# Queries of a fused attention and mixture kernel: one projection per batch, or nine for groups of up to four batches

**Profiler page.** How to read it: one execution, slowest core, us unless ns; L and a number is a source line. 1 busy time by engine, 2 the same in 40 slices (tenths; PEclk the granted TensorE clock), 3 DMA queues, 4 the chain that set the end, 5 groups by cost and what they waited for, 6 DMA issues and landing times.

```text
span 810.3 us, 24665 instructions
## 1 busy us (share of the span) xinstructions
PE 737.3 (91%) x8306; PEld 636.1 (78%) x8306; DVE 548.9 (68%) x1351; ACT 511.7 (63%) x1185; POOL 400.8 (49%) x451
## 2 busy tenths in 40 slices
PE   3689699999999999989999999978889999999997
PEld 3567588878878888877878787757788898989996
DVE  2466467766776776777677676665685958677675
ACT  3355567766776766667676766565565666575663
POOL 7454455554555555455555545212454546464543
PEclk8789899999999999999999999997999999999999
DMA  5999978887988888798788988600010110101000
GB/s 149 179 180 261 193 158 182 183 192 164 187 186 160 192 176 184 175 173 195 152 191 171 189 178 165 150 12 26 6 40 2 46 37 17 53 0 52 0 27 26
DMA packets 93617, 101.48 MB, mean 125 GB/s; under 512 B 35384, under 2 KB 86912, under 8 KB 90496
## 3 DMA queue, kind: packets, MB, share of 16 engines
q1 hardware_dynamic: 93572, 100.89, 57.0%
HBM read 71.39 MB, written 29.21 MB: 124 GB/s over the span
## 4 chain that ended last, share of the span: by engine, by line
PE 63%; DVE 17%; issue 6%; DMA 5%; ACT 4%; SPq 3%; POOL 2%; ACTq 0%; DVEq 0%; POOLq 0%
PE psum L987 9%; PE psum L1101 8%; PE psum L924 7%; PE psum L1087 7%; PE psum L907 7%; PE psum L974 7%; PE psum L963 7%; DVE negmax L710 5%; DMA qs<-mrow 4%; PE psum L1015 3%; PE psum L945 3%; ACT probs L557 3%; DVE probs L866 2%; PE psum L1074 1%; PE psum L997 1%
## 5 line engine op out<-in xcount | busy, mean ns | idle before, releaser
L710 DVE TENSOR_REDUCE negmax<-psum 100x1 f32<-100x361 f32 x512 | 257.3, 528 | 115.0 <-PE psum L907 112.7
L557 ACT ACTIVATE probs<-psum 128x400 f32<-128x400 f32 x384 | 180.4, 510 | 50.6 <-PE psum L974 48.1
L907 PE MATMUL psum<-ks,qs 96*100 96x361 bf16 x512 | 164.2, 332 | 17.8 <-DVE negmax L710 11.1
L512 POOL TENSOR_TENSOR sq_lo<-sq,sq_hi 128x512 fp32r<-128x512 f32 (+2 forms) x84 | 99.0, 1180 | 110.4 <-ACT sq_hi L659 110.4
L974 PE MATMUL psum<-qs,ks 98*128 98x100 bf16 x1536 | 133.9, 209 | 16.6 <-ACT probs L557 7.7
L974 PEld LDWEIGHTS psum<-qs,ks 98*128 98x128 bf16 x1536 | 99.6, 99 | 55.7 <-ACT probs L557 25.5
L866 DVE SCALAR_TENSOR_TENSOR probs<-psum,cw,probs 128x256 f32<-128x256 f32 x200 | 83.4, 476 | 55.9 <-PE psum L1101 55.4
L654 ACT ACTIVATE probs<-psum 128x512 f32<-128x512 f32 (+2 forms) x84 | 46.4, 553 | 73.5 <-PE psum L1087 73.2
L907 PEld LDWEIGHTS psum<-ks,qs 96*100 96x100 bf16 x512 | 63.8, 125 | 35.8 <-DVE negmax L710 29.2
L1101 PE MATMUL psum<-down_hi,sq_hi 128*128 128x256 f32 x300 | 85.9, 286 | 6.3 <-DVE probs L866 2.5
L464 POOL TENSOR_TENSOR ctx_lo<-ctx_raw,ctx_hi 128x722 fp32r<-128x722 f32 x31 | 49.5, 1596 | 72.5 <-ACT ctx_hi L539 72.5
(11 more groups left out here) (129 smaller groups left out, 1732.5 us busy)
## 6 DMA issues: line engine op xcount, KB each, us to landing
kscr<-kp SPq DMA_DIRECT2D x32, 541.5 KB, 6.6
ks<-kscr SPq DMA_DIRECT2D x32, 541.5 KB, 6.8
ctx_raw<-in_ctx_t SPq DMA_DIRECT2D x32, 361.0 KB, 3.4
ks<-kscr SPq DMA_DIRECT2D x32, 361.0 KB, 7.8
qs<-qscr SPq DMA_DIRECT2D x192, 50.0 KB, 7.1
ks<-kscr SPq DMA_DIRECT2D x32, 180.5 KB, 8.8
qscr<-qp SPq DMA_DIRECT2D x32, 150.0 KB, 5.6
xl<-in_x SPq DMA_DIRECT2D x32, 100.0 KB
```

The lines of the kernel that those rows point to most:

```text
L512: nc.gpsimd.tensor_tensor(sq_lo[:, j % 3, 0:n], sq[:, j % 2, 0:n], sq_hi[:, j % 3, 0:n], ALU.subtract).then_inc(lo_ready, 1)
L557: nc.scalar.activation(probs[0:KT, i], psum[0:KT, SCORE_BANK[i % 2], 0:HPU * SQ], ACT.Exp, scale=SCALE).then_inc(exp_ready, 1)
L710: nc.vector.tensor_reduce(negmax[:, h:h + 1], psum[0:SQ, ROW_BANK[h % 2], 0:SK], axis=AX_X, op=ALU.max, negate=True).then_inc(max_ready, 1)
L907: mm(psum[0:SQ, ROW_BANK[h % 2], 0:SK], qs[0:ROWS, b.buf, h], ks[b.buf][0:ROWS, h * SK:(h + 1) * SK], start=True, stop=True).then_inc(row_ ...
```

**Starting point.**

| | before |
|---|---|
| median of 3 runs (lowest, highest) | 812.74 us (810.57, 816.42) |
| profiled execution: its time, its span | 812.14 us, 810.3 us |
| mean granted TensorE clock | 0.967 of full speed |
| TensorE busy | 737.3 us, 91% of the span |
| VectorE, ScalarE, GpSimd busy | 548.9, 511.7, 400.8 us |
| data moved | 101.48 MB, HBM read 71.39 MB, written 29.21 MB |

**Task.**

```python
x = x + tanh(g_xattn) * attention(_layernorm(x), ctx, ctx, Wq, bq, Wk, bk, Wv, bv, Wo, bo)
x = x + tanh(g_ffn) * ffn(_layernorm(x), gate_weight, gate_bias, up, down, shared_up, shared_down)

def attention(query, key, value, ...):            # B=32, Sq=100, Sk=361, E=256, H=16, D=16
    Q = (query @ Wq + bq).reshape(B, Sq, H, D).transpose(0, 2, 1, 3)
    K = (key @ Wk + bk).reshape(B, Sk, H, D).transpose(0, 2, 1, 3)
    V = (value @ Wv + bv).reshape(B, Sk, H, D).transpose(0, 2, 1, 3)
    attn = softmax(einsum('bhqd,bhkd->bhqk', Q, K) / sqrt(D))
    out = einsum('bhqk,bhkd->bhqd', attn, V)
    return out.transpose(0, 2, 1, 3).reshape(B, Sq, E) @ Wo + bo
```

**Patch.** The queries are now computed in nine groups: batch 0, batches 1 to 3, and seven groups of four batches. The first four groups (batches 0 to 11) are in a hand-ordered startup that takes the place of steps -3 to -1; the other five are in steps 0 to 4, one in each. The normalisation moves from VectorE to ScalarE, the two remainders of the split take other engines, the group's x, its transposes and remainders lie in the tiles of the phase 2 weights, and those weights are loaded at the end of step 5. Steps from 5 on have no work on Q but the reading of `qscr`. The startup loads the contexts of batches 1 and 2 and `wv` ahead of the first write of K. The diff is cut to the group functions, the startup orders of the transfers and of TensorE, and their places in a step; the other engines' startups hold the same pieces.

```diff
-K_AT, X_AT, Q_AT, SUM_AT, DIV_AT, ATT_AT, OUT_AT, KR_AT = (0, 3), 5, 7, 2, 3, 6, 8, 7
+K_AT, SUM_AT, DIV_AT, ATT_AT, OUT_AT, KR_AT = (0, 3), 2, 3, 6, 8, 7
+XT_AT, Q_AT = (4, 5), (7, 10)
 SPLIT_AT = 14
 TIMES_V_AT = {9: 0, 15: 1}
 PER_BURST = UNITS // len(TIMES_V_AT)
 FIRST_LN_AT = 12
+
+Q_GROUPS = ((0, 1), (1, 3)) + tuple((b, 4) for b in range(4, B, 4))
+NG = len(Q_GROUPS)
+QN = 4 * SQ
+NX = 5
+EARLY = 4
+STEPS_WITH_Q = NG - EARLY
...
+def chunks(g):
+
+    return -(-Q_GROUPS[g][1] // 2)
+
+
+def chunks_before(g):
+    return sum(chunks(i) for i in range(g))
+
+
+def group_of_batch(b):
+    return next(g for g, (first, n) in enumerate(Q_GROUPS) if first <= b < first + n)
...
-    qscr = nc.dram_tensor("qscr", [B, 3, E, SQ], BF16, kind="Internal").ap()
+    qscr = nc.dram_tensor("qscr", [B, 6, 128, SQ], BF16, kind="Internal").ap()
...
+        up_flat, down_flat = (v[:].rearrange("p a b -> p (a b)") for v in (up_s, down_s))
+        xq = [up_flat[0:SQ, i * 4 * E:(i + 1) * 4 * E].rearrange("p (t e) -> p t e", t=4) for i in range(3)]
+        xq += [v[0:SQ] for v in (xin_even, xn2)]
+        xnt = down_flat[:, 0:2 * CI * QN].rearrange("p (a c n) -> p a c n", a=2, c=CI)
+        qr = down_flat[:, 2 * CI * QN:(2 * CI + 2) * QN].rearrange("p (b a q) -> p b a q", b=4, a=2)
...
             loops = (B - 4) // 3 + 1
-            for s in range(-3, 3):
+            for s in range(6):
                 edge(s)
-            with eng.Fori(1, loops - 1) as k:
+            with eng.Fori(2, loops - 1) as k:
                 for c in range(3):
                     do(*(At(k, c + d) for d in (3, 2, 1, 0, -1)))
             for s in range(3 * (loops - 1), B + 1):
                 edge(s)
+
+        def q_of(s):
+
+            return EARLY + s.n if s is not None and isinstance(s.n, int) and s.n < STEPS_WITH_Q else None
+
+        def x_bank(g):
+            return 2 if g < EARLY else D2
+
+        def q_bank(g, half):
+            return (3, 4)[half] if g < EARLY else D2
...
             def load_ffn_weights():
+                sp.wait_ge(q_parts, NG)
...
+            def load_x(g):
+                first, n = Q_GROUPS[g]
+                wait(sp, xnt_mm, chunks_before(g - NX + 1) if g >= NX else 0)
+                sp.dma_start(xq[g % NX][:, 0:n], x[first * SQ:(first + n) * SQ, :].rearrange("(t p) e -> p t e", p=SQ)).then_inc(xq_in[g % NX], 16)
+
+            def write_q(g):
+                first, n = Q_GROUPS[g]
+                sp.wait_ge(q_parts, g + 1)
+                sp.dma_start(qscr[first:first + n].rearrange("b r p q -> p (b r) q"),
+                             qp[:, g % 2, 0:n].rearrange("p b r q -> p (b r) q")).then_inc(qscr_out[g % 2], 16)
...
+                    write_max(bm)
+                g = q_of(be)
+                if g is not None:
+                    write_q(g)
+                    if g + 2 < NG:
+                        load_x(g + 2)
+                if be is not None and static(be.n) and be.n == STEPS_WITH_Q:
+                    all_q_written()
+                    load_ffn_weights()
+
+
+            def startup():
+                b0, b1, b2 = (At(0, i) for i in range(3))
+                load_context(b0)
+                sp.dma_start(wk_raw, wk.rearrange("(c p) n -> p c n", p=128)).then_inc(wk_in, 16)
+                load_bias(bk_s, bk, bk_in)
+                load_x(0)
+                sp.dma_start(wq_s[:], wq.rearrange("(c p) n -> p c n", p=128)).then_inc(weights_in, 16)
+                load_bias(bq_s, bq, weights_in)
+                load_x(1)
+                load_context(b1)
+                sp.dma_start(wv_raw, wv.rearrange("(c p) n -> p c n", p=128)).then_inc(wv_in, 16)
+                load_x(2)
+                load_context(b2)
+                write_k(b0)
+                write_q(0)
+                load_parts(b0)
+                load_x(3)
+                load_ones()
+                load_consts()
+                write_k(b1)
+                write_q(1)
+                load_context(At(0, 3))
+                load_parts(b1)
+                load_x(4)
+                load_residual(b0)
+                write_k(b2)
+                write_q(2)
+                load_x(5)
+                write_max(b0)
+                write_q(3)
...
+            def q_norm(g):
+
+                p, n = g % 2, Q_GROUPS[g][1]
+                wait(gp, q_xn_ready, g - 1)
+                make_rstd(q_meanvar[:, p, 0:n, 1], q_vareps[:, p, 0:n], q_rstd[:, p, 0:n], SQ, n,
+                          q_meanvar_ready, q_vareps_ready, q_rstd_ready, g + 1)
+                nc.gpsimd.tensor_tensor(q_negmean[:, p, 0:n], q_meanvar[:, p, 0:n, 0], minus_one[0:SQ, 0:n],
+                                        ALU.mult).then_inc(q_rstd_ready, 1)
+                gp.wait_ge(q_rstd_ready, 2 * g + 2)
+                nc.gpsimd.tensor_tensor(q_shift[:, p, 0:n], q_negmean[:, p, 0:n], q_rstd[:, p, 0:n],
+                                        ALU.mult).then_inc(q_norm_ready, 1)
+
+            def q_third(g):
+                n = Q_GROUPS[g][1]
+                gp.wait_ge(q_second, g + 1)
+                nc.gpsimd.tensor_tensor(qp[:, g % 2, 0:n, 4:6], qr[:, 0:n], qp[:, g % 2, 0:n, 2:4],
+                                        ALU.subtract).then_inc(q_parts, 1)
...
+            def q_normalise(g):
+                p, n = g % 2, Q_GROUPS[g][1]
+                act.wait_ge(q_norm_ready, g + 1)
+                for t in range(n):
+                    ins = nc.scalar.activation(xq[g % NX][:, t], xq[g % NX][:, t], ACT.Identity,
+                                               bias=q_shift[:, p, t:t + 1], scale=q_rstd[:, p, t:t + 1])
+                ins.then_inc(q_xn_ready, 1)
+
+            def q_xnt(g, a):
+
+                if a >= chunks(g):
+                    return
+                n = min(2, Q_GROUPS[g][1] - 2 * a) * SQ
+                act.wait_ge(xnt_mm, chunks_before(g) + a + 1)
+                wait(act, q_mm, 2 * (g - 1))
+                nc.scalar.activation(xnt[:, g % 2, :, a * 2 * SQ:a * 2 * SQ + n],
+                                     psum[:, x_bank(g), 0:CI * 2 * SQ].rearrange("p (c q) -> p c q", c=CI)[:, :, 0:n],
+                                     ACT.Copy).then_inc(xnt_ready, 1)
+
+            def q_part1(g, half):
+                n = Q_GROUPS[g][1]
+                act.wait_ge(q_mm, 2 * g + half + 1)
+                if half == 0:
+                    wait(act, qscr_out[g % 2], 16 * (g // 2))
+                nc.scalar.activation(qp[:, g % 2, 0:n, half], psum[:, q_bank(g, half), 0:n * SQ].rearrange("p (b q) -> p b q", q=SQ), ACT.Identity,
+                                     bias=bq_s[:, half:half + 1]).then_inc(q_first, 1)
+
+            def q_part2(g):
+                n = Q_GROUPS[g][1]
+                act.wait_ge(q_rest, 2 * g + 2)
+                nc.scalar.activation(qp[:, g % 2, 0:n, 2:4], qr[:, 0:n], ACT.Copy).then_inc(q_second, 1)
...
+                    if g is not None:
+                        if i in XT_AT:
+                            q_xnt(g, XT_AT.index(i))
+                        if i in Q_AT:
+                            q_part1(g, Q_AT.index(i))
+                        if i == Q_AT[1] + 1:
+                            q_part2(g)
+                        if i == Q_AT[1] + 2 and g + 1 < NG:
+                            q_normalise(g + 1)
...
+            def q_statistics(g):
+                p, n = g % 2, Q_GROUPS[g][1]
+                dve.wait_ge(xq_in[g % NX], 16 * (g // NX + 1))
+                for t in range(n):
+                    nc.vector.bn_stats(q_stats[:, p, t], xq[g % NX][:, t]).then_inc(q_stats_done, 1)
+                wait(dve, q_norm_ready, g - 1)
+                aggregate(q_stats[:, p, n - 1, 0:1], [(q_meanvar[:, p, t], q_stats[:, p, t]) for t in range(n)], SQ,
+                          q_stats_done, Q_GROUPS[g][0] + n).then_inc(q_meanvar_ready, 1)
+
+            def q_remainder(g, half):
+                n = Q_GROUPS[g][1]
+                dve.wait_ge(q_first, 2 * g + half + 1)
+                if half == 0:
+                    wait(dve, q_parts, g)
+                nc.vector.scalar_tensor_tensor(out=qr[:, 0:n, half], in0=psum[:, q_bank(g, half), 0:n * SQ].rearrange("p (b q) -> p b q", q=SQ),
+                                               scalar=bq_s[:, half:half + 1], in1=qp[:, g % 2, 0:n, half], op0=ALU.add, op1=ALU.subtract).then_inc(q_rest, 1)
...
-            def x_transpose(b):
-                pe.wait_ge(xn_ready, b.n + 1)
-                if at_start(b):
-                    pe.wait_ge(made, 4)
-                wait(pe, att0_ready, b.n - 3)
-                if static(b.n) and b.n <= 3:
-                    wait(pe, v_ready, NT * (b.n - 1))
-                    wait(pe, q_ready, b.n)
+            def q_transpose(g, a):
+
+                if a >= chunks(g):
+                    return
+                if a == 0:
+                    pe.wait_ge(q_xn_ready, g + 1)
+                wait(pe, xnt_ready, chunks_before(g) + a)
+                if g >= EARLY and a == 0:
```

(208 more changed lines are left out.)

209 lines of the change are left out of this document (90 added, 119 removed).

**Effect.** New time over old: 1.105, so slower.

The changed kernel takes 898.64 us against 813.99 us, a ratio of 1.105 (95% interval 1.100 to 1.110). It is slower by a tenth; the forecast was 800.5 us.

A forecast was written before the change was run, and what follows sets the result against it. The prediction took TensorE to bound the steady part of phase 1. It summed -25 (steady steps) + 12 (groups) + 2 (transfer waits) - 1 (startup) = -12 us to 800.5 us, with a range of 788 to 812 us.

The forecast's parts named there:

- TensorE sets the pace of the steady part: Phase 1, steps 5 to 28: TensorE, busy 94.61 of 100 us, loses 1.04 us of query work a step, 25 us less.
- A group adds 3.4 - 1.04 = 2.4 us to each of steps 0 to 4: Steps 0 to 4: four matmuls of about 2.7 us and eight transposes of 0.7 us replace one batch's work, together 12 us more.
- The added transfers cost 2 us of waits in all: Steps 0 to 4: 0.3 MB more of x and 0.45 MB more of Q each, estimated at 2 us of waits in all.
- The startup comes out between 2 us less and 6 us more: Startup: nine more batches, about 10 us of TensorE, fill idle stretches and a context wait goes; likeliest 1 us less.
- The burst of the phase 2 weights only moves: Phase 1: the weights' burst, after which the queue held back for 4.32 us, only moves to step 5; no term in the sum.
- The strongest way to the other side: Startup and steps 0 to 4: added transfers delay the row maxima's small transfer by 5 us a step, gain lost, 818 us.

**Why the prediction was wrong.**

The main cause of the slowdown is a late load in the middle of a fixed order. A step is the time from one batch's transpose of the row maxima to the next batch's; each engine runs its work in it in a fixed order. In steps 0 to 4 the load of x for a later group was issued last in a step, behind the 600 KB write of Q, which itself waits for GpSimd's last part. VectorE wants it between two row maxima early in the next step. The load landed 13 to 15 us after its issue, and VectorE stood still for it for 36.7 us in three waits, and in the startup for 6.5 and 6.2 us more. With nothing but these loads of x issued earlier, in the steps and in the startup, the kernel took 854.2 us, not 898.6 us, and its ratio to the kernel before was 1.038, not 1.105. A second cause, bound up with the first, is the writes of Q of four batches at once in pieces of 200 bytes. With the same bytes in pieces of up to 4,800 bytes on top (which leaves out the right placing of Q in memory) the kernel took 836.3 us, a ratio of 1.011. With these wide writes and the loads left late it took 874.2 us, 1.053, in one run: either edit alone takes much of the loss, since a late load is late mostly by the write ahead of it. Together they account for about nine tenths of the 10.5% by the ratios. By the times it is 62.3 of 84.7 us, about three quarters, since the kernel before itself took 814.0 us beside the change, 823.2 us beside the early loads and 830.0 us beside the wide writes; why it did is open, and the change was not measured again there. Moving the statistics to a later place in VectorE's order was not tried.

Point by point (the terms add up to 12 us less than 812.74 us, which is 800.7 and not 800.5 us):

- *TensorE sets the pace of the steady part, and 1.04 us of query work leaves 24 steps, 25 us less.* Right in kind, too large in size. Steps 8 to 30 took 342.2 us and not 359.4 us. All of the 17.2 us are in steps 8 to 28, 0.82 us each; steps 29 and 30, without query work in either kernel, stayed at 13.7 and 14.1 us. A typical step fell from 15.6 to 15.0 us, 0.6 us, and a few that had been longer before, as step 19 with 16.9 us, gave the rest. TensorE's busy time in these 21 steps fell from 315.7 to 297.7 us, 0.85 us a step: the query work had held it for less than the 1.04 us. In all kernels with groups that were run these steps took 342 to 344 us, so this gain doesn't depend on the rest.
- *A group adds 3.4 - 1.04 = 2.4 us to each of steps 0 to 4.* Too small. The matmuls were sized well (1.35 and 1.36 us for the two halves against 2.7 us), the transposes took 0.56 us twice, not 0.7 us in all. But with early loads and wide writes step 0 still took 2.7 us more than before and step 4, which waits for no x and has no normalisation, 4.4 us more (19.9 against 15.5 us). In that step 4 TensorE was busy for 18.44 of 20.0 us at a granted clock of 0.93, where it had been busy for 15.02 of 15.6 us at 1.00: 3.4 of the 4.4 us are its own busy time, part of it by a lower clock, for which the prediction had no term. Steps 1 to 3 also have four normalisations of ScalarE, 1.96 us in a row ahead of an exponential; how much of their length these are is not measured.
- *The added transfers cost 2 us of waits in all.* This is the step that failed most: VectorE alone waited 36.7 us for x in steps 1 to 3. The prediction took the transfers as a volume, so and so many MB at a share of 0.85, and never asked where each stands in the queue and which instruction waits for it. With these waits steps 1 to 3 became 22.0, 13.8 and 21.3 us longer; step 4, which has no load to wait for, became 4.8 us longer. The share could not warn either: it was 0.71 on average in steps 0 to 4 after the change, below the 0.85 of the steady part before.
- *The startup comes out between 2 us less and 6 us more.* It came out 30.2 us more. The free time of the engines that the prediction wanted to fill was there; the fixed orders did not let it be filled: ScalarE stood 18.3 us for the context of batch 3, and TensorE 27.5 us for a row maximum. With early loads it was still 22.1 us more, and with wide writes too 14.8 us more, so here the added work and traffic is a good part by itself. How that splits is open.
- *The burst of the phase 2 weights only moves, from step 1 to step 5.* It moved, and steps 5 to 7 took 60.9 us, not 47.5 us. Against that, step 2 was rid of the 9 us by which it had been longer than its neighbours before. So the move cost some 4 us more than it gave back; with wide writes steps 5 to 7 took 55 us.
- *The strongest way to the other side was a delay of the maxima's small transfer by 5 us a step, 818 us.* The side was right, the mechanism was not what happened: in steps 0 to 4 of the changed kernel that transfer landed in 1.7 to 2.4 us, and it took 3.8 and 7.9 us only in steps 5 and 6. (Five steps of 5 us on top of the forecast would also be some 826 us, not 818.) The delay shows once the loads are early, with 9.53, 8.64 or 7.14 us for that transfer in some steps. What cost the time was a wait ahead of the maxima, not behind them.

The TensorE clock adds a share. In steps 0 to 4 it was granted at 0.77 on average after the change, between its two levels of 1.2 and 2.4 GHz, and the projection of V, 2.17 us in steady steps, took 3.49 us at the start of step 4, and 3.89 us in steps of the kernel with the loads of x early in the steps. It was granted in full (1.00) in the steady part, where TensorE was busy for 94.9 of 100 us, and at 0.77 where it was busy for 103.1 of 153.7 us. That the lower clock follows from the waits is how these rows are read here; no run shows it by itself. What remains at a ratio of 1.011 is the balance of about 17 us gained later against the longer startup and steps 0 to 7.

```profile
76.10:229.80 153.70, 103.07 (x1061) 79.38 (x1058) 62.52 (x154) 69.95 (x147) 39.84 (x42) 0.77 0.71 106
229.80:291.00 61.20, 47.52 (x610) 38.60 (x607) 30.70 (x67) 29.92 (x67) 20.66 (x17) 0.92 0.98 203
```

These are steps 0 to 4 and 5 to 7 after the change: at a share of 0.71 the DMA moved 106 GB/s, where the next stretch moved 203 GB/s at 0.98.

**What to carry to other kernels.**

When work is bundled and moved, write down for every transfer what stands ahead of it in its queue and which instruction of which fixed order waits for it; here the load for the next group belonged at the head of a step, ahead of the large write and not behind it. A bundle also bundles its transfers: what is spread over 32 steps can hide, and the same bytes in small pieces within a few steps fill the DMA engines. Work taken off the pacing engine did pay in the long steady part, but 0.8 us in each of 21 steps is soon spent by three waits of 12 us.

**What the runs showed of the hardware.**

- 600 KB written in pieces of 200 bytes landed in 11.7 us (median of five), in pieces of up to 4,800 bytes in 3.8 us, a factor of three. The bytes were the same and so was the queue; only their layout in memory differed.
- The DMA share is no measure of bytes: 0.99 at 141 GB/s with narrow writes beside 0.72 at 160 GB/s with wide ones, for nearly the same steps.
- A load of 400 KB landed in about 5 us with no such write ahead of it, in 13 to 15 us behind it, and in 6.6 to 7.2 us behind the same bytes in wide pieces. The transfer of the row maxima, 3.1 KB for each of its two rows, took 9.53 us behind large ones, against 1.7 us in most steps.
